# Attention with a ternary FFN gate on eight cores: the second FFN layer by blocks, in f16 halves, and the last masks on GpSimd

## The chip, the cores and the metric

The kernel runs on one Trainium2 chip, on 8 cores at once, each with two of the 16 sequences; there is no exchange between the cores. The time is device microseconds of the slowest core. Three runs of the kernel before took 58.59, 58.67 and 58.85 us, median 58.67.

A core has five engines that work side by side, each through its own list of instructions in order: TensorE (PE: matmuls, results into PSUM), VectorE (DVE), ScalarE (ACT), GpSimd (POOL) and SyncE (SP: starts transfers). They wait for each other by semaphores.

## The reference, cut to what matters

```python
xn = layernorm(x)                                   # x: (16, 256, 128) f32
qkv = xn @ w_qkv.T + b_qkv                          # 16 heads of 8
q, k = rope(q), rope(k)
scores = where(causal, q @ k.T / sqrt(8), lowest)
attn = exp(scores - max) / (sum(exp(scores - max)) + 1e-8)
s = (attn @ v) @ w_out.T + b_out

W1q, W2q = quantize(W1), quantize(W2)               # entries -1, 0, 1
h = relu(xn @ W1q.T + b1)                           # 128 -> 512
g = silu(h @ W2q.T + b2)                            # 512 -> 128
y = x + s * g
```

## The kernel before, in words

A core holds 2 sequences of 256 tokens: 512 tokens. Features lie on the partitions. Heads are handled in four groups n = 0 to 3 (two per sequence), each group in six units, so there are 24 units (unit = 6n + u). A unit is two heads with 256 queries each (kinds 0 and 1, 2 x 256 columns) or four heads with 128 queries each (kind 2, 4 x 128 columns).

Each unit passes twice over its scores. The first pass (`first_pass`, lines 385 and 386) makes scores with queries on the partitions, and VectorE takes their row maxima (`maximum`, line 774). When a group's maxima are there, VectorE splits them into two f16 parts (`split_shift`, lines 781 and 783: "the shift" of that group), TensorE transposes these (`transpose_maxima`, line 395), and VectorE and ScalarE copy them into spare rows of the placed queries (lines 803 and 926). The second pass (`second_pass`, line 438) makes the scores again, transposed and with the maximum already subtracted; ScalarE takes their exponential (`exponential`, line 980), GpSimd sets the entries above the diagonal to zero (`causal`, line 1139), and TensorE multiplies by the values (`weigh`, line 463; the last units in `add_last_sums`, lines 477 and 482). Units 22 and 23 are not masked by GpSimd; for them TensorE adds a mask of -1e30 to the scores by one matmul each (line 441).

The order is written out by hand: a loop over 24 steps on TensorE, and matching loops on VectorE and ScalarE. Step s has the first pass of unit s, the second pass of unit s - 8 (from step 8 on) and other work named by small tables: `FORWARD_AT`, `WEIGH_AT`, `HIGH_H_STEPS`, `WARM_BESIDE_FIRST` and so on. GpSimd has one list: `causal(0)`, `causal(1)`, ... with a few other instructions between.

The FFN lies in between. The first layer (`hidden`, line 556) runs in steps 3 to 6, one block f of 128 hidden features for all tokens each, and `relu` (line 948) writes `hT` in f32. W2 is quantised on VectorE in step 14 (`quantise(1)`, line 761) in two instructions: blocks 0 and 1 to `w2q` in f16, blocks 2 and 3 to `w2q_wide` in f32. The hidden blocks 0 and 1 are split into f16 halves: `high_h` on ScalarE (line 975, in steps 10 and 11) makes the high half, `low_h` on GpSimd (line 1107, after `causal(3)` and `causal(4)`) the low half. The second layer (`feed_forward(t)`, lines 569 to 576) runs in steps 16 to 19, one tile t of 128 tokens per step, each over all four blocks: four f16 matmuls for blocks 0 and 1, two f32 matmuls (two passes each in the trace) for blocks 2 and 3. The bank `tail` collects it; ScalarE takes its tanh after step 20 and VectorE forms the gate (line 867).

`keep_warm` (line 324) are dummy matmuls on zeros: eight at the start, some between the first steps, one each in steps 0, 3 and 10.

Of the kernel before, what the change touches and what calls it, by code (L numbers as in the profile page):

```python
# [6 lines left out]
F16 = mybir.dt.float16  # L7
BF16 = mybir.dt.bfloat16
ALU = mybir.AluOpType
# [3 lines left out]
P = 128  # L13
# [13 lines left out]
MASKED = -1e30  # L27
KINDS = (0, 1, 2)
LAG = 8
MASKED_BY_PE = 22  # L30
PACKS = 4
QUANT1, QUANT2, LATE = 1, 2, 3
SECOND_AT = {**{step: (step - LAG,) for step in range(LAG, 21)}, 21: (13, 14), 22: (15, 16), 23: (17,)}
# [6 lines left out]
QUANTISE_STEPS = (1, 14)  # L40
FORWARD_AT = {16: 0, 17: 1, 18: 2, 19: 3}
GATE_STEP = 19
HALVED = 2
HIGH_H_STEPS = (10, 11)
WEIGH_AT = {14: (0, 0), 15: (0, 1), 20: (1, 0)}

WARM_BESIDE_FIRST = {0: 1, 3: 1, 10: 1}
PROJECT_AT = {1: 2, 2: 3}
WARM_UPS = 8
DIRECT = (6, 3)  # L50
# [22 lines left out]
def attention_ffn_gate(nc, x, pack0_in, pack1_in, pack2_in, pack3_in, rope_in, bias_in, pattern_in, out):  # L73
    NB, S, _ = x.shape
    T = S // P
    NT = NB * T
    TOK = NB * S
    columns = widths(S, 4 * D)
    F = columns[QUANT1]["w1"]
# [7 lines left out]
    with ExitStack() as ctx:  # L87
        def sb(name, shape, dt=F32):
            return ctx.enter_context(nc.sbuf_tensor(name, shape, dt))
# [69 lines left out]
        size = sb("size", [P, 2, F])  # L159
        sign = sb("sign", [P, 2, F], F16)  # L160
        w1q = sb("w1q", [P, F], F16)
        w2q = sb("w2q", [P, F // 2], F16)
        w2q_wide = sb("w2q_wide", [P, F // 2])
        hT = sb("hT", [P, FB, TOK])
        hT_hi = sb("hT_hi", [P, HALVED, TOK], F16)
        hT_lo = sb("hT_lo", [P, HALVED, TOK], F16)
        th = sb("th", [P, TOK])
        gate2 = sb("gate2", [P, TOK])
        sg = sb("sg", [P, NB, S])
# [148 lines left out]
        def _(pe):  # L318
# [89 lines left out]
            def second_pass(unit):  # L408

                n, u = unit // NU, unit % NU  # L410
                b, m, jp, kind = n // 2, n % 2, u // 3, KINDS[u % 3]
                q, k = placed[:, b, jp, m], placed[:, b, jp, 2]
                heads = 2 if kind < 2 else 4
                if u == 0:
                    pe.wait_ge(shift_by_dve, n + 1)
                if u == 3:
                    if n < NG - 1:
                        pe.wait_ge(shift_by_act, n + 1)
                    else:
                        pe.wait_ge(shift_by_dve, NG + 1)  # L420
                if unit == 0:
                    pe.wait_ge(pattern_placed, 16 * J)
                if unit < 2:
                    pe.wait_ge(h_by_act, 3 + unit)
                else:
                    if n < NG - 1 or u < 2:
                        pe.wait_ge(exp_ready, unit - 1)
                    elif u < 4:
                        pe.wait_ge(max_ready, LAST)
                    else:  # L430
                        pe.wait_ge(exp_ready, unit - 3)
                wide = 512 // heads
                keys = slice(0, P) if kind < 2 else slice(P, S)
                queries = slice(S - wide, S)
                masked = unit >= MASKED_BY_PE
                for i in range(heads):
                    g = 2 * kind + i if kind < 2 else i
                    mm = nc.tensor.matmul(keys_bank(unit)[:, wide * i:wide * (i + 1)], k[:, g, keys], q[:, g, queries],  # L438
                                          start=i == 0 or not masked, stop=not masked)
                if masked:  # L440
                    mm = nc.tensor.matmul(keys_bank(unit).rearrange("p (h q) -> p h q", h=heads)[:, :, 0:P], mask_bf[:, :],
                                          ident_bf[:, :].unsqueeze(1).broadcast_to([P, heads, P]), start=False, stop=True)
                mm.then_inc(second_ps, 1)

            def weigh(n, jp):
# [22 lines left out]
            def add_last_sums(u):  # L468

                n, b, unit = NG - 1, NB - 1, NU * (NG - 1) + u  # L470
                if unit < MASKED_BY_PE:
                    pe.wait_ge(causal_ready, unit + 1)
                else:
                    pe.wait_ge(exp_ready, unit + 1)
                if u < 5:
                    for i in range(2):
                        nc.tensor.matmul(pv[QUAD * (2 * (u - 3) + i):QUAD * (2 * (u - 3) + i + 1), 1, 0:S],
                                         values_of(T * b, head_of(3, 2 * (u - 3) + i), 1),
                                         probs[:, n, 1, u - 3, S * i:S * (i + 1)], start=False, stop=False)
                else:  # L480
                    for g in range(G):
                        mm = nc.tensor.matmul(pv[QUAD * g:QUAD * (g + 1), 1, P:S], values_of(T * b + 1, head_of(3, g), 1),
                                              probs[:, n, 1, 2, P * g:P * (g + 1)], start=False, stop=True)
                    mm.then_inc(pv_ps, 1)
# [72 lines left out]
                                          part[:, :, :].rearrange("p b s -> p (b s)"), start=k == 0, stop=k == 1)  # L557
                mm.then_inc(h_ps, 1)

            def feed_forward(t):  # L560

                if t == 0:
                    pe.wait_ge(weights_ready, 3)
                    pe.wait_ge(v_ready, 1)
                    pe.wait_ge(h_by_act, FB)
                    pe.wait_ge(ones_bf_made, 1)
                    pe.wait_ge(bias_ready, 3)
                    pe.wait_ge(h_lo_ready, HALVED)
                    nc.tensor.matmul(tail[:, :], ones_bf[:, :], bias_parts[:, 0:1, :].broadcast_to([P, NT, D]),
                                     start=True, stop=False)  # L570
                tokens = slice(P * t, P * (t + 1))
                for f in range(HALVED):
                    for part in (hT_hi, hT_lo):
                        nc.tensor.matmul(tail[:, tokens], part[:, f, tokens], w2q[:, P * f:P * (f + 1)], start=False, stop=False)  # L574
                for f in range(HALVED, FB):
                    mm = nc.tensor.matmul(tail[:, tokens], hT[:, f, tokens], w2q_wide[:, P * (f - HALVED):P * (f - HALVED + 1)],  # L576
                                          start=False, stop=t == NT - 1 and f == FB - 1)
                mm.then_inc(z_ps, 1)


            def gamma(n):
                if n == 0:
# [110 lines left out]
        def _(dve):  # L693
# [60 lines left out]
            def quantise(n):  # L754

                dve.wait_ge(thr_ready, n + 1)
                dve.wait_ge(size_ready, n + 1)
                dve.wait_ge(sign_ready, n + 1)
                parts = ((w1q, slice(0, F)),) if n == 0 else ((w2q, slice(0, F // 2)), (w2q_wide, slice(F // 2, F)))
                for q, part in parts:  # L760
                    nc.vector.scalar_tensor_tensor(q[:, :], size[:, n, part], thr[:, n:n + 1], sign[:, n, part],
                                                   ALU.is_gt, ALU.mult).then_inc(weights_ready, 1)

            def maximum(unit):

# [140 lines left out]
        def _(act):  # L906
# [81 lines left out]
            for step in range(LAST):  # L988
                if step == 0:
                    bias_second_batch(0)  # L990
                    bias_second_batch(1)
                    size_of(0)
                    sign_of(0)
                if step in PROJECT_AT:
                    bias_second_batch(PROJECT_AT[step])
                if step == 1:
                    size_of(1)
                if step == 2:
                    sign_of(1)
                if step in HIDDEN_AT:  # L1000
                    relu(HIDDEN_AT[step])
                if step in (STACK_STEP, STACK_STEP + 1):
                    stack_copy(1, step - STACK_STEP, 0, pv[:, 0, :])
                for unit in SECOND_AT.get(step, ()):
                    exponential(unit)
                if step == VALUES_COPY_STEP:
                    act.wait_ge(v_ps, 1)
                    act.wait_ge(vaug_made, NT + 1)
                    nc.scalar.copy(vaug[:, :, 1:2 * H + 1:2, 0:DK], tail[:, :].rearrange("p (t h d) -> p t h d", h=H, d=DK)
                                   ).then_inc(v_ready, 1)  # L1010
                if step in HIGH_STEPS:
                    high(1, HIGH_STEPS.index(step))
                if step in HIGH_H_STEPS:
                    high_h(HIGH_H_STEPS.index(step))
                for n in range(NG):
                    at = step - NU * n
                    if at == 6:
                        place_shift(n, 1)
                    if at == LAG + 9:
                        weighted_copy(n)  # L1020
                if step == GATE_STEP + 1:
                    act.wait_ge(z_ps, NT)
                    nc.scalar.activation(th[:, :], tail[:, :], ACT.Tanh, scale=0.5).then_inc(tanh_ready, 1)

            for unit in range(18, LAST):
# [10 lines left out]
        def _(pool):  # L1036
# [113 lines left out]
            low(0)  # L1150
            low(1)
            split_biases_rest()
            for unit in range(MASKED_BY_PE):
                causal(unit)
                if 3 <= unit < 3 + HALVED:
                    low_h(unit - 3)
            pool.wait_ge(sg_ready, 2)
            pool.tensor_tensor(res[:, 1, 0:P], sg[:, 1, 0:P], xs[:, T, :], ALU.add).then_inc(res_by_pool, 1)  # L1158

# [61 lines left out]
```

## Time and profile before

The profile is of one execution, on its slowest core (core 5).

| what | value |
|---|---|
| median of three runs | 58.67 us |
| the profiled execution's own time | 59.21 us |
| span, first to last instruction, core 5 | 57.5 us |
| spans of the eight cores | 56.2 to 57.5 us |
| busy: PE, DVE, ACT, POOL | 50.6, 41.2, 35.9, 33.5 us |
| chain of waits: PE, DVE, DMA | 65%, 13%, 10% of the span |

Between the profiled execution's time and its span lie 1.7 us, before the first and after the last instruction. Busy time of TensorE includes matmuls that overlap in the pipeline, so the chain of waits and the start times say more than the busy share. In the chain, a piece is the time that one group of instructions adds to the chain, shorter than its duration where it overlaps the one before. In a timeline, brackets behind a row give the idle time of the engine before it and which engine's instruction ended it.

### The profile page before, as it was taken

What the parts mean: (1) busy time and instruction counts of PE and PEld (TensorE: products, weight loads), DVE (VectorE), ACT (ScalarE), POOL (GpSimd) and SP (SyncE); (2) the same over time, 40 slices, a digit from 0 to 9 for tenths busy, and PEclk for the clock granted to TensorE, in tenths of its full rate; (3) what the DMA queues carried; (4) which work ended last, traced back from release to release, by engine and by line L of the source; (5) the groups of instructions that cost most, each with busy time, mean ns of one, the idle gap of its engine ahead of it and who ended that gap; (6) DMA issues with size and microseconds to landing.
All of it is one profiled execution on the core that took longest, in us unless ns stands there. A gap on an engine that the chain in (4) does not pass through costs nothing.

```text
span 57.5 us, 1217 instructions; the slowest of 8 cores (56.2 to 57.5 us)
## 1 busy us (share of the span) xinstructions
PE 50.6 (88%) x438; PEld 30.5 (53%) x438; DVE 41.2 (72%) x94; ACT 35.9 (62%) x68; POOL 33.5 (58%) x72
## 2 busy tenths in 40 slices
PE   1999969879997998999999999999989999994910
PEld 0332456456341454687665578987725766651500
DVE  2859706964999969999969963967898785466240
ACT  0920791969987599779999633776794786600500
POOL 5895999709899971298698934223366258000030
PEclk9999999999999999999999999999999999999955
DMA  0696962710049100000393000000000000012003
GB/s 0 164 97 134 225 216 84 231 61 0 0 107 221 37 0 6 11 0 6 78 218 74 0 0 11 0 0 0 0 0 0 0 11 0 0 32 60 0 0 91
DMA packets 2556, 3.13 MB, mean 54 GB/s; under 512 B 349, under 2 KB 1526, under 8 KB 2550
## 3 DMA queue, kind: packets, MB, share of 16 engines
q1 hardware_dynamic: 2370, 2.96, 22.1%
q10 hardware_dynamic: 180, 0.10, 0.7%
q8 instruction: 3, 0.05, 0.3%
q14 instruction: 3, 0.02, 0.1%
HBM read 1.74 MB, written 0.26 MB: 35 GB/s over the span
## 4 chain that ended last, share of the span: by engine, by line
PE 65%; DVE 13%; DMA 10%; issue 3%; ACT 2%; SPq 2%; DVEq 0%
PE scores_q L385 10%; DMA pack<-pack_in 10%; PE pv L463 10%; PE scores_k L438 9%; PE scores_q L386 7%; PE tail L576 3%; DVE mneg L774 2%; PE scores_q L340 2%; PE scores_k L556 2%; PE tail L574 2%; PE tail L542 2%; SPq L285 2%; DVE turn_a L723 2%; PE scores_q L535 2%; PE pv L359 2%
## 5 line engine op out<-in xcount | busy, mean ns | idle before, releaser
L774 DVE TENSOR_REDUCE mneg<-scores_q 128x2 f32<-128x512 f32 (+1 forms) x24 | 16.2, 686 | 2.8 <-PE scores_q L386 2.3
L1139 POOL TENSOR_SCALAR_AFFINE_SELECT probs<-probs 128x256 f32<-128x256 f32 (+1 forms) x22 | 10.9, 499 | 9.3 <-ACT probs L980 8.7
L980 ACT ACTIVATE probs<-scores_k 128x512 f32<-128x512 f32 x22 | 12.6, 598 | 5.6 <-PE scores_k L438 4.9
L438 PE MATMUL scores_k<-placed 128*128 128x256 f16 (+1 forms) x58 | 8.1, 247 | 0.3 <-ACT probs L980 0.2
L386 PE MATMUL scores_q<-mask_bf,ident_bf 128*128 128x256 bf16 (+1 forms) x24 | 7.5, 312 | 0.0
L324 PE MATMUL pv<-warm 128*128 128x512 bf16 x13 | 5.8, 583 | 1.3 <-DVE warm L694 1.3
L463 PE MATMUL pv<-probs,vaug 128*32 128x256 f32 (+1 forms) x112 | 6.1, 332 | 0.0
L438 PEld LDWEIGHTS scores_k<-placed 128*128 128x128 f16 x58 | 4.6, 98 | 2.3 <-issue 0.9
L385 PE MATMUL scores_q<-qk_stack,placed 128*128 128x256 f16 (+1 forms) x40 | 5.8, 247 | 0.0
L463 PEld LDWEIGHTS pv<-probs,vaug 128*32 128x32 f32 x112 | 3.1, 109 | 2.4 <-POOL probs L1139 0.8
L1054 POOL MEMSET placed<- 128x512 f32 x8 | 3.9, 537 | 0.7 <-DVE xn L713 0.7
L803 DVE COPY placed<-misc 32x1024 f16<-32x1024 f16 x5 | 3.4, 688 | 1.1 <-PE misc L395 1.0
L1158 POOL TENSOR_TENSOR res<-sg,xs 128x128 f32<-128x128 f32 x1 | 0.5, 455 | 6.1 <-DVE sg L883 6.1
L324 PEld LDWEIGHTS pv<-warm 128*128 128x128 bf16 x13 | 1.7, 138 | 3.7 <-issue 2.4
L385 PEld LDWEIGHTS scores_q<-qk_stack,placed 128*128 128x128 f16 x40 | 2.9, 98 | 1.4 <-DVE mneg L774 0.4
L948 ACT ACTIVATE hT<-scores_k,pack 128x512 f32<-128x512 f32 x4 | 2.8, 688 | 1.3 <-PE scores_k L556 1.1
L385 PE MATMUL scores_q<-qk_stack 32*128 32x256 f16 (+1 forms) x24 | 3.5, 243 | 0.1
L926 ACT COPY placed<-misc 32x1024 f16<-32x1024 f16 x3 | 3.0, 1004 | 0.4 <-PE misc L395 0.4
L386 PEld LDWEIGHTS scores_q<-mask_bf,ident_bf 128*128 128x128 bf16 x24 | 2.3, 97 | 1.7 <-issue 1.3
L1129 POOL TENSOR_TENSOR turned_lo<-turned,turned_hi 128x256 f16<-128x256 f32 x2 | 1.3, 670 | 2.4 <-ACT turned_hi L932 2.4
L385 PEld LDWEIGHTS scores_q<-qk_stack 32*128 32x128 f16 x24 | 1.3, 92 | 2.7 <-issue 1.6
L1029 ACT ACTIVATE onT<-misc,pack 128x128 f32<-128x128 f32 x1 | 0.4, 368 | 3.7 <-PE misc L530 3.7
(160 smaller groups left out, 113.0 us busy)
## 6 DMA issues: line engine op xcount, KB each, us to landing
placed<-qk_stack SPq DMA_DIRECT2D x8, 128.0 KB, 2.4
pack<-pack_in SPq DMA_DIRECT2D x2, 256.0 KB, 4.9
placed<-pattern_in SPq DMA_DIRECT2D x4, 128.0 KB, 2.7
pack<-pack_in SPq DMA_DIRECT2D x1, 258.0 KB, 5.8
xs<-x SPq DMA_DIRECT2D x2, 128.0 KB, 2.9
pack<-pack_in SPq DMA_DIRECT2D x1, 131.0 KB, 3.8
y<-res SPq DMA_DIRECT2D x1, 128.0 KB, 1.9
y<-res SPq DMA_DIRECT2D x1, 64.0 KB, 1.6
```

Source lines behind the costliest of these rows:

```text
L324: nc.tensor.matmul(bank, warm[:, 0:bank.shape[0]], warm[:, :], start=True, stop=True)
L385: nc.tensor.matmul(blocks[:, i, keys], q[:, g, queries], k[:, g, keys], start=i == 0, stop=False)
L386: nc.tensor.matmul(blocks[:, :, queries], ident_bf[:, :], mask_bf[:, :].unsqueeze(1).broadcast_to([P, heads, P]), start=False, stop=True). ...
L438: mm = nc.tensor.matmul(keys_bank(unit)[:, wide * i:wide * (i + 1)], k[:, g, keys], q[:, g, queries], start=i == 0 or not masked, stop=not ...
L463: mm = nc.tensor.matmul(bank[QUAD * g:QUAD * (g + 1), P * tile:S], values_of(T * b + tile, h, jp), p, start=tile == 0 and jp == 0, stop=ti ...
L774: nc.vector.tensor_reduce(dst, src, axis=AX_X, op=ALU.max, negate=True).then_inc(max_ready, 1)
L803: dve.tensor_copy(placed[other:other + QUAD, b, jp, m, :, :], misc[own:own + QUAD, :].bitcast(F16)[:, 0:S].unsqueeze(1).broadcast_to([QUAD ...
L926: nc.scalar.copy(placed[other:other + QUAD, b, jp, m, :, :], misc[own:own + QUAD, :].bitcast(F16)[:, 0:S].unsqueeze(1).broadcast_to([QUAD, ...
L948: nc.scalar.activation(hT[:, f, :], hidden_bank(f), ACT.Relu, bias=b1[:, f:f + 1]).then_inc(h_by_act, 1)
L980: nc.scalar.activation(probs[:, n, u // 3, KINDS[u % 3], :], keys_bank(unit), ACT.Exp, scale=SCALE).then_inc(exp_ready, 1)
L1054: pool.memset(placed[:, b, jp, m, :, :].rearrange("p g s -> p (g s)").bitcast(F32), 0.0).then_inc(placed_cleared, 1)
L1139: nc.gpsimd.affine_select(out=view, in_=view, pattern=[[0, heads], [1, P]], compare_op=ALU.is_ge, fill=0.0, base=0, channel_multiplier=-1) ...
```

## The change

The second layer's blocks all go through f16 halves now. `w2q` is one f16 tile of 512 columns, written by one instruction on VectorE; `w2q_wide` is gone. `high_h` runs for four blocks, in steps 10, 11, 14 and 15 behind the exponentials of these steps; `low_h` follows `causal(3)`, `causal(4)`, `causal(7)` and `causal(8)`. `feed_forward(f)` works by block: in step 16 + f it waits for the two halves of block f and runs the high half against the four token tiles, then the low half. The mask matmuls of units 22 and 23 are gone, and GpSimd's `causal` covers all 24 units. The dummy matmul of step 10 is gone.

```diff
-MASKED_BY_PE = 22
-HALVED = 2
-HIGH_H_STEPS = (10, 11)
+HIGH_H_STEPS = (10, 11, 14, 15)
+LOW_H_AFTER = (3, 4, 7, 8)
-WARM_BESIDE_FIRST = {0: 1, 3: 1, 10: 1}
+WARM_BESIDE_FIRST = {0: 1, 3: 1}
...
-        w2q = sb("w2q", [P, F // 2], F16)
-        w2q_wide = sb("w2q_wide", [P, F // 2])
+        w2q = sb("w2q", [P, F], F16)
...
-                if masked:
-                    mm = nc.tensor.matmul(keys_bank(unit).rearrange("p (h q) -> p h q", h=heads)[:, :, 0:P], mask_bf[:, :],
-                                          ident_bf[:, :].unsqueeze(1).broadcast_to([P, heads, P]), start=False, stop=True)
...
-                if unit < MASKED_BY_PE:
-                    pe.wait_ge(causal_ready, unit + 1)
-                else:
-                    pe.wait_ge(exp_ready, unit + 1)
+                pe.wait_ge(causal_ready, unit + 1)
...
-                tokens = slice(P * t, P * (t + 1))
-                for f in range(HALVED):
-                    for part in (hT_hi, hT_lo):
-                        nc.tensor.matmul(tail[:, tokens], part[:, f, tokens], w2q[:, P * f:P * (f + 1)], start=False, stop=False)
-                for f in range(HALVED, FB):
-                    mm = nc.tensor.matmul(tail[:, tokens], hT[:, f, tokens], w2q_wide[:, P * (f - HALVED):P * (f - HALVED + 1)],
-                                          start=False, stop=t == NT - 1 and f == FB - 1)
+                pe.wait_ge(h_hi_by_act, f + 1)
+                pe.wait_ge(h_lo_ready, f + 1)
+                for part in (hT_hi, hT_lo):
+                    for t in range(NT):
+                        tokens = slice(P * t, P * (t + 1))
+                        mm = nc.tensor.matmul(tail[:, tokens], part[:, f, tokens], w2q[:, P * f:P * (f + 1)], start=False,
+                                              stop=f == FB - 1 and part is hT_lo and t == NT - 1)
...
-                parts = ((w1q, slice(0, F)),) if n == 0 else ((w2q, slice(0, F // 2)), (w2q_wide, slice(F // 2, F)))
-                for q, part in parts:
-                    nc.vector.scalar_tensor_tensor(q[:, :], size[:, n, part], thr[:, n:n + 1], sign[:, n, part],
-                                                   ALU.is_gt, ALU.mult).then_inc(weights_ready, 1)
+                nc.vector.scalar_tensor_tensor((w1q, w2q)[n][:, :], size[:, n, :], thr[:, n:n + 1], sign[:, n, :],
+                                               ALU.is_gt, ALU.mult).then_inc(weights_ready, 1)
...
-            for unit in range(MASKED_BY_PE):
+            for unit in range(LAST):
                 causal(unit)
-                if 3 <= unit < 3 + HALVED:
-                    low_h(unit - 3)
+                if unit in LOW_H_AFTER:
+                    low_h(LOW_H_AFTER.index(unit))
```

GpSimd's list before, from the mask of unit 4 on (`AFFINE_SELECT` is `causal`, `TENSOR_TENSOR` on `hT_lo` is `low_h`):

```order
45 L1139 AFFINE_SELECT probs<-probs 128x2x128 [waits exp_ready]
46 L1107 TENSOR_TENSOR hT_lo<-hT,hT_hi 128x512 [waits h_by_act,h_hi_by_act]
47 L1139 AFFINE_SELECT probs<-probs 128x512 [waits exp_ready]
48 L1139 AFFINE_SELECT probs<-probs 128x2x128 [waits exp_ready] x2
49 L1139 AFFINE_SELECT probs<-probs 128x512 [waits exp_ready]
50 L1139 AFFINE_SELECT probs<-probs 128x2x128 [waits exp_ready] x2
```

The same place in the changed kernel, whose line numbers are 14 lower here:

```order
45 L1125 AFFINE_SELECT probs<-probs 128x2x128 [waits exp_ready]
46 L1093 TENSOR_TENSOR hT_lo<-hT,hT_hi 128x512 [waits h_by_act,h_hi_by_act]
47 L1125 AFFINE_SELECT probs<-probs 128x512 [waits exp_ready]
48 L1125 AFFINE_SELECT probs<-probs 128x2x128 [waits exp_ready] x2
49 L1093 TENSOR_TENSOR hT_lo<-hT,hT_hi 128x512 [waits h_by_act,h_hi_by_act]
50 L1125 AFFINE_SELECT probs<-probs 128x512 [waits exp_ready]
51 L1093 TENSOR_TENSOR hT_lo<-hT,hT_hi 128x512 [waits h_by_act,h_hi_by_act]
52 L1125 AFFINE_SELECT probs<-probs 128x2x128 [waits exp_ready] x2
```

The two new differences stand before and after the mask of unit 8 (the 128x512 select in row 50); the masks of units 9 and 10 come directly behind the second.

VectorE's list before, in step 14 and around it (`TENSOR_REDUCE` is a unit's maximum, `SCALAR_TENSOR_TENSOR` into `w2q` the quantising, `TENSOR_SCALAR` into `mparts` the first instruction of a shift):

```order
50 L774 TENSOR_REDUCE mneg<-scores_q 128x2 [waits first_ps]
51 L774 TENSOR_REDUCE mneg<-scores_q 128x4 [waits first_ps]
52 L761 SCALAR_TENSOR_TENSOR w2q<-size,thr,sign 128x256 [waits sign_ready,size_ready,thr_ready]
53 L761 SCALAR_TENSOR_TENSOR w2q_wide<-size,thr,sign 128x256
54 L774 TENSOR_REDUCE mneg<-scores_q 128x2 [waits first_ps] x2
55 L774 TENSOR_REDUCE mneg<-scores_q 128x4 [waits first_ps]
56 L781 TENSOR_SCALAR mparts<-mneg 128x4x4 [waits max_ready]
```

And in the changed kernel:

```order
50 L760 TENSOR_REDUCE mneg<-scores_q 128x2 [waits first_ps]
51 L760 TENSOR_REDUCE mneg<-scores_q 128x4 [waits first_ps]
52 L747 SCALAR_TENSOR_TENSOR w2q<-size,thr,sign 128x512 [waits sign_ready,size_ready,thr_ready]
53 L760 TENSOR_REDUCE mneg<-scores_q 128x2 [waits first_ps] x2
54 L760 TENSOR_REDUCE mneg<-scores_q 128x4 [waits first_ps]
55 L767 TENSOR_SCALAR mparts<-mneg 128x4x4 [waits max_ready]
```

The two instructions of 256 elements have become one of 512; nothing else moves on VectorE.

## Rows read from the trace of the kernel before

**Rows 1.** The page: busy time and clock in 40 slices
```profile
PE 50.6 (88%) x438; PEld 30.5 (53%) x438; DVE 41.2 (72%) x94; ACT 35.9 (62%) x68; POOL 33.5 (58%) x72
...
PEclk9999999999999999999999999999999999999955
```
**Rows 2.** Chain of waits: start us, us on the chain, what
```profile
26.69 0.22 PE tail L324
...
27.61 0.37 PE scores_q L385 x2
...
32.61 0.86 PE pv L463 x16
...
34.34 0.22 PE tail L574 x4
34.56 0.50 PE tail L576 x4
...
48.86 0.22 PE scores_k L441
...
51.40 0.26 PE pv L482 x8
```
**Rows 3.** Timeline of GpSimd: start us, duration us, instruction [idle before <-releaser]
```profile
16.91 0.71 POOL L1120 TENSOR_TENSOR turn_b<-qk_biased,tables 128x256 f32<-128x256 f32 x1
...
21.17 0.67 POOL L1129 TENSOR_TENSOR turned_lo<-turned,turned_hi 128x256 f16<-128x256 f32 x1 [0.24 <-ACT turned_hi L932]
...
30.25 1.15 POOL L1107 TENSOR_TENSOR hT_lo<-hT,hT_hi 128x512 f16<-128x512 f32 x1
31.66 0.90 POOL L1139 TENSOR_SCALAR_AFFINE_SELECT probs<-probs 128x512 f32<-128x512 f32 x1 [0.25 <-ACT probs L980]
...
34.83 0.64 POOL L1139 TENSOR_SCALAR_AFFINE_SELECT probs<-probs 128x512 f32<-128x512 f32 x1 [1.12 <-ACT probs L980]
36.42 0.41 POOL L1139 TENSOR_SCALAR_AFFINE_SELECT probs<-probs 128x256 f32<-128x256 f32 x1 [0.96 <-ACT probs L980]
```
**Rows 4.** Timeline of VectorE, same columns
```profile
16.36 1.81 DVE L761 SCALAR_TENSOR_TENSOR w1q<-size,thr,sign 128x512 f16<-128x512 f32 x1
...
21.42 0.45 DVE L781 TENSOR_SCALAR mparts<-mneg 128x16 f16<-128x16 f32 x1
...
26.78 0.68 DVE L774 TENSOR_REDUCE mneg<-scores_q 128x2 f32<-128x512 f32 x1
...
31.59 0.47 DVE L761 SCALAR_TENSOR_TENSOR w2q<-size,thr,sign 128x256 f16<-128x256 f32 x1
31.98 0.85 DVE L761 SCALAR_TENSOR_TENSOR w2q_wide<-size,thr,sign 128x256 f32<-128x256 f32 x1
...
36.27 0.17 DVE L781 TENSOR_SCALAR mparts<-mneg 128x16 f16<-128x16 f32 x1
36.48 0.38 DVE L783 SCALAR_TENSOR_TENSOR mparts<-mparts,mneg 128x16 f16<-128x16 f16 x1
...
41.85 0.68 DVE L867 SCALAR_TENSOR_TENSOR gate<-th,tail 128x512 f32<-128x512 f32 x1
```
**Rows 5.** Busy time by stretch: length, PE, PEld, DVE, ACT, POOL, PEclk, DMA
```profile
30.00:32.00 2.00, 2.00 (x29) 1.08 (x28) 1.97 (x5) 1.98 (x3) 1.75 (x3) 1.00 0.33 74
```
**Rows 6.** Timeline of ScalarE
```profile
28.21 0.62 ACT L975 CAST hT_hi<-hT 128x512 f16<-128x512 f32 x1
...
32.64 0.60 ACT L980 ACTIVATE probs<-scores_k 128x512 f32<-128x512 f32 x1 [0.57 <-PE scores_k L438]
34.16 0.60 ACT L980 ACTIVATE probs<-scores_k 128x512 f32<-128x512 f32 x1 [0.93 <-PE scores_k L438]
...
49.17 0.59 ACT L980 ACTIVATE probs<-scores_k 128x512 f32<-128x512 f32 x1
```
**Rows 7.** Timeline of TensorE, step 18
```profile
37.64 0.30 PE L395 MATMUL misc<-ident_h,mparts 128*64 128x128 f16 x2
```
**Rows 8.** Waits: who waited for whom, us, times, longest
```profile
PEld misc L514 <- DVE onT L814: 0.2, 1, 0.2
```

## What was predicted before the result was known

> **What bounds the kernel now.** I read the page first. TensorE is busy 88% of the span, and its clock stands at the full level (2.4 GHz) in all but the last two slices [rows 1]. So a matmul that goes is worth its full-speed time, provided nothing else ends at the same place. Busy shares do not show that, so the chain of waits comes next, in order of time [rows 2]. From step 7 to the end of the last attention sums nearly all its pieces are matmuls, one behind the other; TensorE works in program order. In steps 16 to 19 each step has two pieces of the second FFN layer, four f16 matmuls in 0.22 us and the four passes of two f32 matmuls in 0.50 us. At two other places the chain runs through TensorE although another engine ends within 0.1 us of it: at 27.61 (first pass of step 12) and at 32.61 (attention sums of units 3 to 5). For these I read the timelines of GpSimd, VectorE and ScalarE around the edits, looking for what each engine does next to the instructions that are added [rows 3 to 6], then TensorE's own waits behind them [rows 7, 8].
>
> **The change part by part.** Times are of the profiled execution; unit n is one group of heads, causal(n) its masking on GpSimd, low(f) the new or old difference that makes the low half of block f.
>
> The FFN matmuls. A f16 matmul of 128 columns costs 0.22/4 = 0.055 us with its weight load. A block of the new form is eight of them, 0.44 us, where 0.22 + 0.50 = 0.72 us stood [rows 2]. Four times 0.28 us: -1.12 us, all of it on TensorE between 34.1 and 39.3, where the chain is TensorE's.
>
> The dummy matmul of step 10 is a piece of 0.22 us [rows 2]. The next thing that TensorE waits for is the maximum of unit 10, 26.78 + 0.68 = 27.46 on VectorE [rows 4], plus about 0.05 us of signalling; so step 12 begins at 27.51 and not at 27.61, a gain of 0.10 us. It does not reach the end: the sums at 32.61 wait for causal(5), which ends at 31.66 + 0.90 = 32.56 [rows 3] and hangs on ScalarE, busy in 1.98 of 2.00 us there [rows 5] with work that TensorE had ready long before. What the 0.10 us does is to move VectorE's quantising from 31.59 to 31.49. If that cover were gone, the dummy would be worth -0.10 us, and at most its -0.22.
>
> Quantising W2 in one instruction. Before, VectorE ran two: w2q from 31.59 for 0.47 us, and w2q_wide from 31.98 for 0.85 us, though both do the same number of elements [rows 4]. GpSimd started causal(5) at 31.66, and it took 0.90 us where the select of the same size at 34.83 took 0.64 [rows 3]. The 0.26 us between them end at 31.92, 0.14 us before w2q's end: I read that GpSimd stood still while w2q ran, and that w2q_wide then stood still behind causal(5). One instruction over 512 elements holds on longer: undisturbed about 0.73 us, an estimate from w2q's 0.47 and the 0.68 us of the gate product, an instruction of the same kind with 512 elements that reads PSUM [rows 4]. From 31.49 it ends at 32.22, causal(5) gets going at 32.08, ends at 32.72, and the sums begin at 32.77: +0.16 us. From below: without any such standing still causal(5) would end at 31.66 + 0.64 = 32.30, and TensorE would come at 32.50, which is -0.10. From above: w1q, the same instruction on W1, took 1.81 us beside GpSimd [rows 4]; then causal(5) ends near 33.80 and the term is +1.24. I take +0.16, since w2q is the nearer row (same step, same neighbour on GpSimd). The Trainium skill ("SBUF — State Buffer", "Who interferes with whom") has VectorE and GpSimd share one pair of ports, which an instruction of VectorE with two SBUF inputs or one of GpSimd holds to its end; causal(5) with 0.90 against 0.64 us agrees.
>
> ScalarE's two copies. A copy of this form lasts 0.62 us; the exponentials of units 7 and 8 had 0.57 and 0.93 us of idle time before them [rows 6]. The first copy fills its gap, and as successive instructions overlap by about 0.1 us, it makes nothing late; price 0, and 0.05 us if they did not overlap.
>
> GpSimd's two differences, 1.15 us each [rows 3]. low(2) follows causal(7) and fits into the 1.12 us that GpSimd idled before causal(8). low(3) follows causal(8): that started at 34.83, now 0.16 later, so low(3) runs from about 35.59 to 36.74. Into this falls VectorE's shift of units 12 to 17, two small instructions, one at 36.27 and one at 36.48 [rows 4]. With one FFN block shortened they come at 36.27 + 0.16 - 0.28 = 36.15. At 21.42 the same first instruction took 0.45 us in place of 0.17 and ended 0.03 us after the difference that GpSimd ran from 21.17 for 0.67 us [rows 3, 4]; at 36.48 the second took 0.38 us and ended 0.03 us behind causal(9) (36.42 for 0.41). So the first ends no earlier than 36.77, and the second meets causal(9), which by then is waiting directly behind low(3). If VectorE gets in between, the shift is done near 37.23; if GpSimd goes straight on, near 37.37, as it did at 16.91, where its next product took an ordinary 0.71 us while w1q had been waiting since 16.36 [rows 3, 4]. TensorE transposes this shift; that began at 37.64 [rows 7] and with three blocks shortened would begin at 37.64 + 0.16 - 0.84 = 36.96. It now begins at 37.28 to 37.42: +0.32 to +0.46. Bounds: 0 if the two engines do not hold each other up, +0.46 from above; a gain is excluded, since these engines get only more work. I take +0.39, the middle. What is queued behind it: on VectorE the maximum of unit 18, the copy of the shift (0.7 us) and the maximum of unit 19; the copy is then done near 38.5, and the second pass of unit 12, which needs it, starts at about 39.0, so this costs nothing more.
>
> By the same section of the Trainium skill whoever issues first gets the pair, and VectorE would go ahead of causal(9): the term would be +0.32 and the sum -0.64. The row at 16.91 speaks against that order, and by it the sum would be -0.50.
>
> The masks of units 22 and 23. TensorE loses pieces of 0.22 us [rows 2] and half of that for half the columns, 0.33 us. But the instruction behind them, the bias of the first output projection (line 514), waits for VectorE's copy of the features, and its weight load is shown waiting on it [rows 8]. So TensorE would stand still instead: 0, bounds -0.33 and 0. On GpSimd two selects come in. The last exponential starts at 49.17 and lasts 0.59 us [rows 6], now 0.11 earlier; its select of 0.64 us ends near 50.4, and TensorE takes that unit at 51.40 [rows 2]. Price 0; were this 1 us of cover gone, the select's 0.64 would be on the path.
>
> Sum: -1.12 + 0.16 + 0.39 = -0.57 us. The profiled execution took 59.21 us (span 57.5, 1.7 around it), so 58.64 by it; the median of the runs is 58.67, 0.54 lower, so 58.10 us.
>
> **Rivals.** First, VectorE and GpSimd do not hold each other up in the new order: -1.12 - 0.10 = -1.22, 57.45 us. For it: most pairs of instructions of the two engines overlap undisturbed, and a tenth of a us decides whether two of them meet. Against it: the rows at 21.42, 31.66 and 36.48. If only one of the two terms appears, -0.96 (the quantising's alone) or -0.83 (the shift's, with the quantising at -0.10): 57.7 to 57.8 us.
> Second, on the other side: the one wide quantising behaves like w1q, 1.81 us, and GpSimd is kept out all that time. Place: the sums at 32.61. Price +1.24, sum -1.12 + 1.24 + 0.39 = +0.51, 59.18 us. It decides from a quantising of 0.73 + 0.57 = 1.30 us on. For it is the only row of this very shape; against it that w2q_wide, too, was long only for as long as GpSimd was busy.
> Third, the clock. TensorE would now wait about 0.3 us at 32.4 and again at 37.0, with a dummy fewer before. If the chip granted 1.2 GHz after one of these, each us of matmuls there would take two; one such us would already eat the gain (59.1 us and more). Against it: the granted level stayed full through all waits up to 54 us [rows 1].
> Fourth, the gain is mostly lost: the shift gets two more GpSimd instructions ahead of it (0.41 us each), so that VectorE's queue becomes the bound of steps 18 to 20; -0.57 + 0.4 = -0.17, 58.5 us, about no change.
>
> **How the numbers follow.** What a measurement of this kernel can tell from no change is about 0.5%, 0.29 us. Forecast 0.42 (57.9 to 58.3); no holding up 0.25; only one of the terms 0.12; gain mostly lost 0.11; wide quantising 0.07; clock 0.03. Faster: 0.42 + 0.25 + 0.12 = 0.79; within: 0.11; slower 0.10. The range goes from 57.4, the first rival, to 58.6, which leaves out the slower cases and little else.
>
> **What would show it.** In the chain after: eight f16 matmuls in 0.44 us per block, four times; if a block is longer, the first term is wrong. One w2q of 0.7 to 0.8 us, a select of unit 5 of about 1.06 us, and sums released by GpSimd; a select of 0.64 would speak for the first rival. The first instruction of the shift at 0.5 us or more, and TensorE's transposition waiting on VectorE in step 18; no wait there takes the third term away. The projection's bias still waiting on VectorE. I am wrong if TensorE's pieces between 39 and 51 us are not all earlier by one and the same amount.

## The result, and the profile after

The changed kernel takes 58.22 us (median of 20 runs, 57.94 to 58.97) beside 58.75 us for the kernel before in the same sessions (20 runs). The ratio is 0.9915 with a 95% interval of 0.9890 to 0.9941: 0.50 us faster, 0.35 to 0.65. Forecast were 58.1 us and -0.57 us.

The page of the profile after, on its slowest core (core 0, span 56.7 us, the execution itself 58.43 us); the lines answer to [rows 1], and the third is the chain's shares by engine:

```profile
PE 48.7 (86%) x435; PEld 29.2 (51%) x435; DVE 41.1 (73%) x93; ACT 36.9 (65%) x70; POOL 36.9 (65%) x76
...
PEclk9999999999999999999999999999999999999755
...
PE 48%; DVE 17%; ACT 12%; DMA 10%; issue 4%; POOL 2%; SPq 2%; DVEq 0%
```

ScalarE has gained 1.0 us and GpSimd 3.4 us of work, TensorE has lost 1.9. TensorE's share of the chain was 65% and is 48%: other engines now stand at places where matmuls stood. Where, the chain of waits shows in order of time (start us, us on the chain, what); these pieces answer to [rows 2]:

```profile
31.23 1.19 POOL probs L1125
32.41 0.04 issue
32.46 0.86 PE pv L457 x16
...
34.19 0.45 PE tail L565 x8
...
35.11 0.70 DVE mneg L760
35.81 0.02 issue
35.83 0.65 DVE mparts L767
36.48 0.02 issue
36.51 0.33 DVE mparts L769
36.84 0.04 issue
36.88 0.30 PE misc L393 x2
...
37.84 0.45 PE tail L565 x8
...
47.91 0.28 PE misc L505
```

Three things are to be seen. A block of the second layer is 0.45 us where 0.22 + 0.50 stood. The sums of units 3 to 5 (32.46) begin when GpSimd's select of unit 5 ends, and the transposition of step 18 (36.88) when VectorE's two shift instructions end. The bias of the first output projection (47.91) comes behind VectorE's copy, without the masks.

The two executions differ in how soon the first weights arrived, so starts are compared by their distance from one and the same matmul, the first pass of step 12 (27.61 before, 27.18 after in the timelines of TensorE). The table holds such distances, in us, for all the kernels of this study; each is the difference of two start times on the slowest core. Being counted from step 12, they do not show what moves step 12 itself; for that the dummy's experiment looks further ahead.

| kernel | sums of units 3-5 | first FFN matmul | transposition, step 18 | sums, step 20 | first output bias | last projection |
|---|---|---|---|---|---|---|
| before | 5.00 | 6.57 | 10.03 | 12.30 | 21.34 | 26.29 |
| changed | 5.28 | 6.84 | 9.70 | 11.70 | 20.73 | 25.68 |
| quantising split | 5.00 | 6.57 | 9.43 | 11.42 | 20.45 | 25.40 |
| no difference of block 3 | 5.27 | 6.84 | 9.48 | 11.47 | 20.50 | 25.46 |
| dummy back | 5.27 | 6.84 | 9.69 | 11.68 | 20.71 | 25.67 |
| masks on TensorE | 5.27 | 6.84 | 9.69 | 11.68 | 20.71 | 25.67 |
| difference in halves | 5.27 | 6.84 | 9.48 | 11.47 | 20.50 | 25.45 |
| both | 5.00 | 6.57 | 9.21 | 11.20 | 20.23 | 25.18 |
| both, late dummies | 5.00 | 6.57 | 9.20 | 11.19 | 20.22 | 25.18 |

Between before and changed, the sums are 0.28 us later, the last projection is 0.61 us earlier. So of the 1.12 us that TensorE no longer spends on the FFN, 0.28 are lost at the first place and some 0.22 at the second, which is what the experiments are about.

The instructions themselves, GpSimd first (timeline: start us, duration us, instruction, idle before and its releaser), then VectorE, then TensorE; they answer to [rows 3, 4, 7]:

```profile
31.23 1.18 POOL L1125 TENSOR_SCALAR_AFFINE_SELECT probs<-probs 128x512 f32<-128x512 f32 x1 [0.25 <-ACT probs L966]
...
35.28 1.16 POOL L1093 TENSOR_TENSOR hT_lo<-hT,hT_hi 128x512 f16<-128x512 f32 x1
36.39 0.42 POOL L1125 TENSOR_SCALAR_AFFINE_SELECT probs<-probs 128x256 f32<-128x256 f32 x1
```

```profile
31.16 0.74 DVE L747 SCALAR_TENSOR_TENSOR w2q<-size,thr,sign 128x512 f16<-128x512 f32 x1
...
35.83 0.64 DVE L767 TENSOR_SCALAR mparts<-mneg 128x16 f16<-128x16 f32 x1
36.51 0.32 DVE L769 SCALAR_TENSOR_TENSOR mparts<-mparts,mneg 128x16 f16<-128x16 f16 x1
```

```profile
27.18 0.37 PE L383 MATMUL scores_q<-qk_stack 32*128 32x256 f16 x2 [0.26 <-DVE mneg L760]
...
36.88 0.30 PE L393 MATMUL misc<-ident_h,mparts 128*64 128x128 f16 x2 [0.16 <-DVE mparts L769]
```

The select took 0.90 us before and takes 1.18; the quantising of 512 elements began 0.07 us ahead of it and lasted 0.74 us, as estimated. The shift's first instruction ends at 36.47, 0.03 us after GpSimd's difference (35.28 + 1.16 = 36.44), and its second at 36.83, 0.02 us after the select behind it.

### The profile page after: what moved, and what is told of

It reads as the page before. It is cut to its first block, busy times and chain, and to the rows that moved or that the text cites. A ratio compares the mean times of both kernels' runs of the same rounds, so it can differ in the third digit from the quotient of the medians.

```text
span 56.7 us, 1221 instructions; the slowest of 8 cores (55.9 to 56.7 us)
## 1 busy us (share of the span) xinstructions
PE 48.7 (86%) x435; PEld 29.2 (51%) x435; DVE 41.1 (73%) x93; ACT 36.9 (65%) x70; POOL 36.9 (65%) x76
## 4 chain that ended last, share of the span: by engine, by line
PE 48%; DVE 17%; ACT 12%; DMA 10%; issue 4%; POOL 2%; SPq 2%; DVEq 0%
DMA pack<-pack_in 10%; PE pv L457 8%; PE scores_q L383 7%; ACT probs L966 6%; PE scores_k L435 6%; PE scores_q L384 5%; DVE mneg L760 4%; POOL probs L1125 2%; PE scores_q L526 2%; DVE mparts L767 2%; PE scores_q L338 2%; PE scores_k L547 2%; ACT placed L912 2%; PE tail L565 2%; SPq L283 2%
## 5 line engine op out<-in xcount | busy, mean ns | idle before, releaser
L1125 POOL TENSOR_SCALAR_AFFINE_SELECT probs<-probs 128x256 f32<-128x256 f32 (+1 forms) x24 | 12.1, 507 | 7.0 <-ACT probs L966 6.1
L322 PE MATMUL pv<-warm 128*128 128x512 bf16 x13 | 5.2, 535 | 1.3 <-DVE warm L682 1.3
L1093 POOL TENSOR_TENSOR hT_lo<-hT,hT_hi 128x512 f16<-128x512 f32 x4 | 4.6, 1157 | 0.0
```

The source lines that it names most:

```text
L322: nc.tensor.matmul(bank, warm[:, 0:bank.shape[0]], warm[:, :], start=True, stop=True)
L1093: pool.tensor_tensor(hT_lo[:, f, :], hT[:, f, :], hT_hi[:, f, :], ALU.subtract).then_inc(h_lo_ready, 1)
L1125: nc.gpsimd.affine_select(out=view, in_=view, pattern=[[0, heads], [1, P]], compare_op=ALU.is_ge, fill=0.0, base=0, channel_multiplier=-1) ...
```

## Experiments

Each was compared with the kernel before, run beside it on the same chip, in five rounds; the first four experiments were on one chip, the last three on another. "Changed" is the changed kernel with its 0.9915. It was not run again in these sessions, so an experiment is set against it by two ratios to the kernel before, and by the traces.

**One quantising or two.** Theory: VectorE and GpSimd keep each other out, and the longer instruction of VectorE delays the select.

```diff
-                    pe.wait_ge(weights_ready, 2)
+                    pe.wait_ge(weights_ready, 3)
...
-                nc.vector.scalar_tensor_tensor((w1q, w2q)[n][:, :], size[:, n, :], thr[:, n:n + 1], sign[:, n, :],
-                                               ALU.is_gt, ALU.mult).then_inc(weights_ready, 1)
+                for part in (slice(0, F),) if n == 0 else (slice(0, F // 2), slice(F // 2, F)):
+                    nc.vector.scalar_tensor_tensor((w1q, w2q)[n][:, part], size[:, n, part], thr[:, n:n + 1], sign[:, n, part],
+                                                   ALU.is_gt, ALU.mult).then_inc(weights_ready, 1)
```

> The changed kernel with W2 quantised in two instructions of 256 elements again, both to f16. Theory (VectorE and GpSimd keep each other out): the select of unit 5 takes about 0.9 us instead of 1.18, the attention sums of units 3 to 5 begin 0.28 us earlier against everything before them, and the whole is 0.28 us faster than the changed kernel, about 0.90 us under the kernel before (ratio near 0.985). Rival (the select is slow for a reason of its own, as ScalarE's new copies or the new order on GpSimd): select still 1.18 us, time as the changed kernel, ratio 0.9915.

Measured: ratio 0.9835 (0.9792 to 0.9878), 57.89 us. The timelines of this kernel, GpSimd and then VectorE:

```profile
31.00 0.90 POOL L1126 TENSOR_SCALAR_AFFINE_SELECT probs<-probs 128x512 f32<-128x512 f32 x1 [0.25 <-ACT probs L967]
```

```profile
30.93 0.47 DVE L748 SCALAR_TENSOR_TENSOR w2q<-size,thr,sign 128x256 f16<-128x256 f32 x1
...
31.33 0.85 DVE L748 SCALAR_TENSOR_TENSOR w2q<-size,thr,sign 128x256 f16<-128x256 f32 x1
```

The select is back at 0.90 us, the sums at 5.00 and the last projection at 25.40, 0.28 us earlier than in the changed kernel; the second half, though it now writes f16, takes the 0.85 us of the old f32 one, so its length came from standing behind the select and not from its type. ScalarE's copies and GpSimd's list are those of the changed kernel, which rules the rival out. The Trainium skill ("SBUF — State Buffer", "Who interferes with whom") says that an instruction of VectorE with two SBUF inputs and one of GpSimd that reads SBUF contend, and that the engine that comes second waits for the other's whole instruction; the trace agrees: the select's two lengths differ by 1.18 - 0.90 = 0.28 us, the instructions of VectorE ahead of it by 0.74 - 0.47 = 0.27 us.

**The shift without GpSimd's last difference.** The low half of block 3 is not made, and block 2's stands in its place in the matmuls, so a part of the FFN is missing.

```diff
-LOW_H_AFTER = (3, 4, 7, 8)
+LOW_H_AFTER = (3, 4, 7)
-                pe.wait_ge(h_lo_ready, f + 1)
+                pe.wait_ge(h_lo_ready, min(f + 1, 3))
-                        mm = nc.tensor.matmul(tail[:, tokens], part[:, f, tokens], w2q[:, P * f:P * (f + 1)], start=False,
+                        mm = nc.tensor.matmul(tail[:, tokens], part[:, f if part is hT_hi else min(f, 2), tokens], w2q[:, P * f:P * (f + 1)], start=False,
```

> The changed kernel without GpSimd's low half of block 3; TensorE runs the same matmuls, with block 2's low half in its place, so that part of the FFN is left out. Theory (the shift of units 12 to 17 stands still behind that difference): the shift's first instruction takes 0.17 us instead of 0.64, the transposition of step 18 begins without a wait of TensorE, and the whole is 0.23 us faster than the changed kernel (ratio near 0.9875). Rival (VectorE's own queue sets the transposition): the instruction gets short but the wait stays, time as the changed kernel.

Measured: 0.9873 (0.9831 to 0.9915), 58.04 us. VectorE's timeline, and TensorE's behind it:

```profile
35.66 0.17 DVE L767 TENSOR_SCALAR mparts<-mneg 128x16 f16<-128x16 f32 x1
35.87 0.38 DVE L769 SCALAR_TENSOR_TENSOR mparts<-mparts,mneg 128x16 f16<-128x16 f16 x1
```

```profile
36.49 0.30 PE L393 MATMUL misc<-ident_h,mparts 128*64 128x128 f16 x2
```

The first instruction is down to 0.17 us, the transposition carries no wait, and it and everything behind it is 0.22 us earlier (9.48 against 9.70). That is the price of this wait.

**The dummy matmul.**

```diff
-WARM_BESIDE_FIRST = {0: 1, 3: 1}
+WARM_BESIDE_FIRST = {0: 1, 3: 1, 10: 1}
```

> The changed kernel with the dummy matmul of step 10 put back. Theory (step 12 waits for VectorE's maximum of unit 10 with or without it): no piece after step 12 moves, ratio to the kernel before as the changed kernel's, within 0.1 us. Rival (it is on the path): 0.1 to 0.2 us slower than the changed kernel. Second rival (it keeps the clock up): granted clock after step 10 higher and faster than the changed kernel.

Measured: 0.9883 (0.9840 to 0.9926), 58.23 us; the interval takes in the changed kernel's 0.9915. TensorE's timeline, with the dummy between the first passes of steps 10 and 12:

```profile
25.39 0.38 PE L383 MATMUL scores_q<-qk_stack,placed 128*128 128x256 f16 x2
...
25.94 0.38 PE L322 MATMUL tail<-warm 128*128 128x512 bf16 x1
...
27.02 0.37 PE L383 MATMUL scores_q<-qk_stack 32*128 32x256 f16 x2
```

From the first pass of step 10, ahead of the dummy, to that of step 12 it is 1.63 us here, 1.63 in the changed kernel (25.55 to 27.18) and 1.64 before (25.97 to 27.61), and no distance behind step 12 differs by more than 0.02 us from the changed kernel's. The clock's rival finds nothing: on the slowest cores the granted clock is 1.00 in every stretch of 2 us from 24 to 52 us in both kernels, and its mean by core 0.975 to 0.998 here, 0.968 to 0.998 in the changed kernel. Taking the dummy away is worth nothing, because step 12 waits for VectorE in either case.

**The masks of the last two units.** TensorE masks them again, by the lines of the kernel before, and GpSimd's list ends at unit 21.

```diff
+                if masked:
+                    mm = nc.tensor.matmul(keys_bank(unit).rearrange("p (h q) -> p h q", h=heads)[:, :, 0:P], mask_bf[:, :],
+                                          ident_bf[:, :].unsqueeze(1).broadcast_to([P, heads, P]), start=False, stop=True)
...
-            for unit in range(LAST):
+            for unit in range(MASKED_BY_PE):
                 causal(unit)
```

> The changed kernel with the masks of units 22 and 23 on TensorE again, none by GpSimd for them. Theory (the matmul behind them waits for VectorE's copy of the features anyway): the bias matmul of the first output projection starts at the same distance from the sums before it, within 0.05 us, time as the changed kernel within 0.1 us. Rival (TensorE is the bound there): 0.33 us slower than the changed kernel. Second rival (the two selects of GpSimd cost in the tail): up to 0.1 us faster.

Measured: 0.9922 (0.9883 to 0.9960), 58.48 us: no difference from the changed kernel. The output bias starts at 20.71, the changed kernel's at 20.73, with the two masks directly ahead of it, in TensorE's timeline:

```profile
48.05 0.27 PE L440 MATMUL scores_k<-ident_bf,mask_bf 128*128 128x256 bf16 x1
...
48.39 0.38 PE L440 MATMUL scores_k<-ident_bf,mask_bf 128*128 128x512 bf16 x1
48.63 0.28 PE L513 MATMUL misc<-bias_parts,ones_bf 128*128 128x256 bf16 x1
```

Neither rival shows: the matmuls lay wholly beside VectorE's copy, and the selects lie beside TensorE's sums.

**The same work of GpSimd, in two pieces.** If VectorE may go ahead whenever an instruction of GpSimd ends, halving the difference of block 3 shortens the wait without taking work away.

```diff
-                pool.tensor_tensor(hT_lo[:, f, :], hT[:, f, :], hT_hi[:, f, :], ALU.subtract).then_inc(h_lo_ready, 1)
+                for tokens in (slice(0, TOK // 2), slice(TOK // 2, TOK)) if f == FB - 1 else (slice(0, TOK),):
+                    pool.tensor_tensor(hT_lo[:, f, tokens], hT[:, f, tokens], hT_hi[:, f, tokens], ALU.subtract
+                                       ).then_inc(h_lo_ready, 1)
-                pe.wait_ge(h_lo_ready, f + 1)
+                pe.wait_ge(h_lo_ready, f + 1 if f < FB - 1 else FB + 1)
```

> The changed kernel with GpSimd's difference of block 3 in two instructions of 256 tokens each (all else as it is). Theory (an instruction of VectorE goes ahead when GpSimd's running instruction ends): the shift's first instruction ends with the first half, the second with the second half, about 0.25 us earlier than now although GpSimd does as much work; TensorE's transposition of step 18 moves forward by 0.2 us, ratio near 0.988. Rival (GpSimd keeps the ports from one instruction to the next): the first instruction of the shift ends only after both halves, the transposition starts as late as in the changed kernel or 0.1 us later, ratio 0.9915 or above.

Measured: 0.9828 (0.9785 to 0.9872), 57.85 us. Timelines of VectorE, GpSimd and TensorE:

```profile
35.83 0.17 DVE L767 TENSOR_SCALAR mparts<-mneg 128x16 f16<-128x16 f32 x1
36.04 0.56 DVE L769 SCALAR_TENSOR_TENSOR mparts<-mparts,mneg 128x16 f16<-128x16 f16 x1
```

```profile
35.27 1.30 POOL L1094 TENSOR_TENSOR hT_lo<-hT,hT_hi 128x256 f16<-128x256 f32 x2
36.52 0.86 POOL L1127 TENSOR_SCALAR_AFFINE_SELECT probs<-probs 128x256 f32<-128x256 f32 x2
```

```profile
36.66 0.30 PE L393 MATMUL misc<-ident_h,mparts 128*64 128x128 f16 x2
```

The two halves take 1.30 us together, longer than the 1.16 us of the whole, and the wait is gone all the same: the first shift instruction slips in around the end of the first half, the second ends 0.03 us after the second half (36.60 against 36.57), and the transposition needs no wait (9.48). What holds VectorE here is the one instruction that GpSimd is in, not GpSimd's queue. The first half ends at 35.94, 0.11 us after the shift's first instruction began, which keeps its 0.17 us; no other place of the seam was tried. The trace's gain over the changed kernel is 0.23 us; the time's, 0.9915 to 0.9828, is larger, but the intervals nearly touch, the two were measured in different sessions, and I go by the trace.

**Both.** The split quantising and the halved difference together.

> The changed kernel with both: W2 quantised in two instructions of 256 elements, and the difference of block 3 in two halves. Theory: both savings add, 0.28 + 0.2 us, so that nearly the whole 1.12 us of TensorE reaches the end: last projection 1.1 us earlier than in the kernel before, ratio near 0.981. Rival (the second wait is hidden behind another once the first is gone): as with the split quantising alone, 0.985.

Measured: 0.9833 (0.9787 to 0.9879), 57.85 us. In the trace the savings add: the last projection is at 25.18, 1.11 us earlier than before, practically the whole 1.12 us. In its timeline of TensorE the reference matmul and the last projection's first:

```profile
27.02 0.26 PE L383 MATMUL scores_q<-qk_stack 32*128 32x256 f16 x1 [0.26 <-DVE mneg L761]
...
52.20 0.38 PE L526 MATMUL scores_q<-pack,onT 128*128 128x128 f32 x1
```

The times cannot tell this kernel from either of its halves: three ratios between 0.9828 and 0.9835, each uncertain by 0.0045 (0.26 us). They do beat the changed kernel, whose interval begins at 0.9890 where theirs end at 0.9879 or below, though it was measured in other sessions.

**The clock's fall at the end.** In the profile after, the last projection took 1.16 us on the slowest core (TensorE's timeline):

```profile
52.86 1.16 PE L526 MATMUL scores_q<-pack,onT 128*128 128x128 f32 x4
```

Before it was 0.86 us on all eight cores. The clock of that core had fallen to the lower level (1.2 GHz) during these matmuls: granted were 0.76 from 52 to 54 us and 0.50 from 54 to 56, and the clock row shows a 7 in the third slice from the end where [rows 1] has a 9. TensorE waits twice shortly before, 0.39 and 0.45 us. One dummy in each wait, on top of "both":

```diff
             open_last_projection()
+            keep_warm(1, second_bank[:, 1, :])
             last_heads_to_tokens(0)
             last_heads_to_tokens(1)
+            keep_warm(1, tail[:, :])
```

> The kernel with both, and one dummy matmul of 512 columns each in TensorE's two waits before the last projection. If the clock's fall there follows from these waits, the granted clock stays full through the last projection on all cores (its matmuls 0.86 us, never 1.16) and the time is 0 to 0.1 us lower than without them. If the fall comes regardless of them, the last projection is long on some cores all the same and the time does not change.

Measured: 0.9804 (0.9762 to 0.9846), 57.73 us; last projection 0.86 to 0.87 us on all cores, 25.18 from step 12 as in "both". But without the dummies "both" showed 0.86 us on all cores in its profile too, so there was nothing here for them to mend, and the intervals overlap almost wholly. Whether the dummies help, and what decides when the clock falls, stays open. The profiles of the nine kernels, 72 cores in all, show the clock falling during the last projection on six: it took 1.16 and 0.88 us in the changed kernel, 0.96 without the difference of block 3, 0.93 and 1.04 with the masks on TensorE, and 0.96 with the difference in halves. The other five kernels, the one before and "both" among them, show it on no core, though TensorE's two waits are 0.39 and 0.45 us on the slowest cores of these two as well; so the waits alone do not decide it.

## Why the prediction came out as it did, point by point

The sum was near (-0.57 forecast; -0.61 in the trace, -0.50 in the times), but one small term was missed and two were mis-sized, in opposite directions. That the total came so near is in part luck: the misses of +0.12 us at the quantising and -0.17 us at the shift nearly cancel.

- *The FFN matmuls, -1.12 us*: held. Blocks of 0.45 us, and the kernel with both repairs is 1.11 us earlier in the trace. From the sums of step 20 to the last projection the changed kernel is earlier by one amount, 0.60 to 0.61 us, as the forecast asked.
- *The dummy matmul, -0.10 us at step 12*: missed. I took 0.05 us of signalling from VectorE's maximum to step 12, and so held 27.61 to be a start set by TensorE. The changed kernel starts at the same distance from the maximum (26.36 + 0.68 = 27.04, start 27.18: 0.14 us), now with a wait of 0.26 us shown. Before, it was 0.15 us (27.46 to 27.61), not within 0.1 us as I had read it. The signalling was the mis-sized number: before, too, step 12 waited for VectorE and the chain put it down to TensorE with 0.05 us of "issue". The dummy is worth 0 even there.
- *The wide quantising, +0.16 us*: mechanism held, size missed, +0.28. It lasts 0.74 us (0.73 estimated) and keeps the select out as reckoned. But the 0.10 us by which VectorE was to start earlier came from the dummy's term, and with that gone the quantising starts where it did (3.98 us behind step 12 in both kernels). Without that 0.10 my own sum was +0.26.
- *The shift behind the new difference, +0.39 us*: mechanism held, size missed, +0.22. The wait starts and ends where foreseen (first instruction 0.64 us, end with GpSimd's next select). Two things were off. TensorE came later by the 0.12 us of the term above, which hardly changes the wait, as both sides move by it. And the select behind the difference neither stood back for VectorE nor pushed it away: it began 0.05 us before the difference ended and ran its ordinary 0.42 us, while the first shift instruction ended beside it. I had put either the one or the other in between, at 0.1 us and more. One reading was wrong without effect: the second pass of unit 12 belongs to step 20 and begins at 40.00 in the changed kernel, not near 39.0, while ScalarE's part of the shift's copy ends at 38.22 (37.22 + 1.00).
- *ScalarE's copies, 0; masks, 0*: held, the masks by experiment. The exponential of unit 7, behind the first copy, starts at the same distance from step 12 as before, 5.03 us (32.64 - 27.61 and 32.21 - 27.18).
- *Rivals*: the first (no holding up) would have been -1.22; the runs show both holds, each by itself. The second (a quantising of 1.81 us) is out with 0.74. The fourth does not show: the chain runs through TensorE from step 18 to step 21. Of the third, a piece came true where I had not looked: the clock held through the new waits in mid-kernel, but in four of the nine profiles it fell early enough on one or two cores to lengthen the last projection, by 0.3 us on the slowest core of the changed kernel. That it makes the times gain a little less than the trace is not shown; their interval, 0.35 to 0.65 us, takes in the trace's 0.61.

## What to carry to other kernels

Work that moves from the busiest engine into another's gaps is paid for where that other engine shares something: here a longer instruction on VectorE or GpSimd held the other one up, and 0.5 of 1.12 us went back that way. Look at what the neighbouring engine does during each new instruction, and if they meet in front of a wait, cut the instruction in two rather than the work; it worked here at two places, and where the cut has to lie was not tried. And a start that the chain gives to an engine "by issue" just behind another engine's end may well be that other engine's.

## What the runs showed of the hardware that was not expected

A long elementwise instruction split in two cost GpSimd 0.14 us (1.30 against 1.16) and won 0.22 us on the path, since VectorE's first small instruction ends just behind the seam and the second at the end of the second half. The seam can be free for both: at the end of GpSimd's difference the shift's first instruction ended 0.03 us later, and the select that followed was not lengthened (0.42 us). Signalling from VectorE to a matmul was 0.05 us at the transposition (36.83 to 36.88) but 0.14 us at step 12, where the matmuls change from 128 to 32 rows; that the change of rows is the reason was not tried. The row that spoke for GpSimd keeping the ports, its product at 16.91 that took an ordinary 0.71 us while w1q waited [rows 3, 4], remains unexplained; w1q ended 0.55 us behind it, at 18.17, and GpSimd's following product took 1.06 us (17.70) where the next of its form took 0.73 (20.21). At the places of this change VectorE was never passed over.
